# Two graph-attention edge loops: 40 steps in a loop turn instead of 8, with the block and tile numbers still loaded eight at a time

**Trace summary.** How to read it: one execution, slowest core, us unless ns; L and a number is a source line. 1 busy time by engine, 2 the same in 40 slices (tenths; PEclk the granted TensorE clock), 3 DMA queues, 4 the chain that set the end, 5 groups by cost and what they waited for, 6 DMA issues and landing times.

```text
span 3752.2 us, 89886 instructions
## 1 busy us (share of the span) xinstructions
PE 3256.2 (87%) x16822; PEld 2611.1 (70%) x16823; DVE 2704.5 (72%) x9076; ACT 2666.2 (71%) x8154; POOL 1947.2 (52%) x1958
## 2 busy tenths in 40 slices
PE   3899999999999998796999999999999724599993
PEld 2788888888888887575777777777776524366662
DVE  4488888888888887785888888888888797112112
ACT  1399999999999997535999999999998523121210
POOL 1176666666666663035777777777774025211110
PEclk9999999999999999998999999999999855799997
DMA  5265555555555553006666666666664453121215
GB/s 133 72 146 136 136 136 136 136 136 136 136 136 136 136 136 80 11 0 169 155 151 153 151 151 152 152 151 152 151 152 102 85 139 90 54 87 64 75 54 147
DMA packets 306981, 450.94 MB, mean 120 GB/s; under 512 B 53204, under 2 KB 244869, under 8 KB 306922
## 3 DMA queue, kind: packets, MB, share of 16 engines
q0 software_dynamic: 94336, 247.57, 26.1%
q1 hardware_dynamic: 212586, 202.75, 22.7%
HBM read 399.95 MB, written 49.87 MB: 120 GB/s over the span
## 4 chain that ended last, share of the span: by engine, by line
PE 50%; issue 17%; DVE 16%; DVEq 6%; ACT 4%; SPq 3%; DMA 2%; POOL 1%; ACTq 1%; POOLq 0%
PE ps L919 12%; PE ps L885 9%; PE ps L1015 6%; PE ps L1005 6%; DVE zs L1305 4%; PE ps L864 4%; PE ps L899 3%; PE ps L895 3%; PE ps L907 2%; PE ps L926 2%; DVE zs L1288 2%; DVEq L1248 2%; PE ps L839 1%; DVE nlog L1288 1%; ACT ST L747 1%
## 5 line engine op out<-in xcount | busy, mean ns | idle before, releaser
L635 POOL DMA_INDIRECT xj<-xl_table,src_step x1760 | 1727.4, 981 | 736.7 <-issue 418.0
L919 PE MATMUL ps<-XR,ST 128*128 x3520 | 956.6, 394 | 98.8 <-ACT ST L747 70.5
L885 PE MATMUL ps<-xj,Es 128*125 128x258 f32 x3520 | 917.6, 383 | 4.5 <-ACT Es L717 2.1
L1288 DVE CUSTOM_DVE_ANT_0 zs<-zs,att_relu 128x256 f32<-128x256 f32 x1760 | 782.1, 481 | 9.6 <-ACT zs L711 4.3
L919 PEld LDWEIGHTS ps<-XR,ST 128*128 128x128 f32 x3520 | 600.8, 190 | 246.7 <-issue 199.1
L885 PEld LDWEIGHTS ps<-xj,Es 128*125 128x125 f32 x3520 | 621.3, 188 | 103.6 <-DVE HD L1263 22.7
L1305 DVE TENSOR_TENSOR zs<-xj,ps 128x514 f32<-128x514 f32 x880 | 602.2, 684 | 69.9 <-PE ps L919 57.7
L1263 DVE SCALAR_TENSOR_TENSOR HD<-HD,resc,ps 125x258 f32 x880 | 423.4, 481 | 266.1 <-PE ps L885 194.8
L711 ACT ACTIVATE zs<-zs 128x512 f32<-128x512 f32 x880 | 545.7, 620 | 27.1 <-issue 13.1
L724 ACT ACTIVATE mpos<-dst_b,node_off 125x256 f32<-125x256 f32 x880 | 438.9, 499 | 30.6 <-DMA ST<-ea_rows 30.4
L1279 DVE CUSTOM_DVE_ANT_0 mk<-mpos,ps,old_min 125x256 f32<-125x256 f32 x880 | 419.9, 477 | 46.4 <-issue 17.9
(11 more groups left out here) (243 smaller groups left out, 4010.8 us busy)
## 6 DMA issues: line engine op xcount, KB each, us to landing
dst_b<-dst_rows SPq DMA_DIRECT2D x880, 128.0 KB
xj<-xl_table,src_step POOLq DMA_INDIRECT x1760
XR<-in_L_ffn_w SPq DMA_DIRECT2D x16, 1024.0 KB, 7.8
ST<-ea_rows SPq DMA_DIRECT2D x880, 2.0 KB
xl_table<-XL SPq DMA_DIRECT2D x10, 1128.8 KB
tok_buf<-mpos SPq DMA_DIRECT2D x1, 7869.0 KB
XR<-tok_buf SPq DMA_DIRECT2D x8, 903.0 KB
y_tok<-mpos SPq DMA_DIRECT2D x1, 6144.0 KB
```

The lines of the kernel that those rows point to most:

```text
L635: g.indirect_dma_start(xj[:, s, u, :], None, xl_table[l], bass.IndirectOffsetOnAxis(src_step[:, u, k:k + 1], 0)).then_inc(s_xj[s], 16)
L885: mm = t.matmul(ps[0:PB, 6, 0:WT], Es[:, s, u, :], xj[:, r, u, :], start=u == 0, stop=u == G - 1)
L919: mm = t.matmul(ps[:, 2 * s + u, 0:W], ST[:, r, u * P:(u + 1) * P], XR[:, bass.ds(blocks[j], 1), :].rearrange("p o w -> p (o w)"), start=T ...
L1288: return v.tensor_tensor_reduce(zs[:, s, u, 0:D], zs[:, s, u, 0:D], att_relu[:, :], 1.0, zs[:, s, u, D:W], ALU.mult, ALU.add, nlog[:, r, u ...
```

**Starting point.**

| what | value |
|---|---|
| median of 3 runs | 3752.55 us |
| the profiled execution's own time, and its span | 3754.45 us, 3752.2 us |
| busy share of the span | PE 87%, VectorE 72%, ScalarE 71%, GpSimd 52% |
| first and last addition of `xj` (L1305), 440 in each layer | 187.2 us, 2883.8 us |
| idle time of PE before L919, released by ScalarE's L747 | 70.5 us |
| instruction fetches in the whole trace | queue 14: 43 packets, 0.35 MB; queue 8: 16 packets, 0.26 MB |
| issue to landing of a DMA | `y_tok<-XR,xj` 2.4 us, `Wlr<-in_L_gnn_Wl` 3.2 us |

**Task.**

```python
def _gatv2(x, src, dst, eattr, Wl, Wr, We, att, b, n):
    xl = x @ Wl
    xr = x @ Wr
    ee = eattr @ We
    xj = xl[src]
    h = jax.nn.leaky_relu(xj + xr[dst] + ee, SLOPE)
    logits = h @ att
    m = jax.ops.segment_max(logits, dst, n)
    ex = jnp.exp(logits - m[dst])
    denom = jax.ops.segment_sum(ex, dst, n)
    alpha = ex / denom[dst]
    out = jax.ops.segment_sum(xj * alpha[:, None], dst, n)
    return out + b
...
h = _gatv2(x, src, dst, eattr, Wl1, Wr1, We1, att1, b1, n)
h = _prelu(_bn_train(h, g1, beta1), a1)
h = _gatv2(h, src, dst, eattr, Wl2, Wr2, We2, att2, b2, n)
h = _bn_train(h, g2, beta2)
return _prelu(residual + h, a2)
```

**Change tried.** The body of the loop holds 40 steps instead of 8, so 10 turns a layer follow the 40 written-out steps, where there were 54 after 8. The loads of block and tile numbers stay as they were, eight numbers each at every eighth step, now inside the turn as well. VectorE and ScalarE keep the 40 block numbers of a turn in registers. No arithmetic, transfer or wait between engines changes.

```diff
-    UN = 8
+    UN = 40
+    BL = 8
     LAG = 5
-    assert STEPS % UN == 0
+    assert STEPS % UN == 0 and UN % BL == 0
...
                 for k, j in periods(sp, STEPS, UN, 0):
-                    if j == 0:
+                    if j % BL == 0:
                         _, tiles = nc.values_load_multi_w_load_instructions(
-                            tile_of[0:1, bass.ds(k, UN)], engines=SP_ONLY, min_val=0, max_val=T - 1,
+                            tile_of[0:1, bass.ds(k, BL)], engines=SP_ONLY, min_val=0, max_val=T - 1,
                             skip_runtime_bounds_check_because=IN_RANGE)
...
-                    sp.dma_start(dst_b[:, s, :], dst_rows[bass.ds(tiles[j] * TE, TE)].partition_broadcast(P)).then_inc(s_row[s], 16)
+                    sp.dma_start(dst_b[:, s, :], dst_rows[bass.ds(tiles[j % BL] * TE, TE)].partition_broadcast(P)).then_inc(s_row[s], 16)
...
                 for k, j in periods(act, STEPS, UN, LAG):
                     if j == 0:
                         held = [act.snap(r, min_val=0, max_val=NB - 1) for r in old] if not (isinstance(k, int) and k == 0) else None
-                        if live(k, 0, STEPS):
-                            _, blocks = nc.values_load_multi_w_load_instructions(
-                                block_of[0:1, bass.ds(k, UN)], engines=ACT_ONLY, min_val=0, max_val=NB - 1,
-                                skip_runtime_bounds_check_because=IN_RANGE)
+                        blocks = []
+                    if j % BL == 0 and live(k, 0, STEPS):
+                        _, more = nc.values_load_multi_w_load_instructions(
+                            block_of[0:1, bass.ds(k, BL)], engines=ACT_ONLY, min_val=0, max_val=NB - 1,
+                            skip_runtime_bounds_check_because=IN_RANGE)
+                        blocks.extend(more)
...
-                        if j == 0:
+                        if j % BL == 0:
                             _, blocks = nc.values_load_multi_w_load_instructions(
-                                block_of[0:1, bass.ds(k, UN)], engines=PE_ONLY, min_val=0, max_val=NB - 1,
+                                block_of[0:1, bass.ds(k, BL)], engines=PE_ONLY, min_val=0, max_val=NB - 1,
                                 skip_runtime_bounds_check_because=IN_RANGE)
```

More of the change, by code:

```diff
@@ L492, in _ @@
                         sp.wait_ge(s_sT, k - 3)
-                    sp.dma_start(dst_b[:, s, :], dst_rows[bass.ds(tiles[j] * TE, TE)].partition_broadcast(P)).then_inc(s_row[s], 16)
-                    sp.dma_start(ST[PB:PB + 2, s, :], ea_rows[:, bass.ds(tiles[j] * TE, TE)]).then_inc(s_row[s], 16)
+                    sp.dma_start(dst_b[:, s, :], dst_rows[bass.ds(tiles[j % BL] * TE, TE)].partition_broadcast(P)).then_inc(s_row[s], 16)
+                    sp.dma_start(ST[PB:PB + 2, s, :], ea_rows[:, bass.ds(tiles[j % BL] * TE, TE)]).then_inc(s_row[s], 16)
                 if l == 0:
@@ L919, in _ @@
                             mm = t.matmul(ps[:, 2 * s + u, 0:W], ST[:, r, u * P:(u + 1) * P],
-                                          XR[:, bass.ds(blocks[j], 1), :].rearrange("p o w -> p (o w)"), start=True, stop=True)
+                                          XR[:, bass.ds(blocks[j % BL], 1), :].rearrange("p o w -> p (o w)"), start=True, stop=True)
                         mm.then_inc(s_z, 1)
@@ L1246, in _ @@
                         held = [dve.snap(r, min_val=0, max_val=NB - 1) for r in old] if not (isinstance(k, int) and k == 0) else None
[L1247 to L1250, removed]
+                        blocks = []
+                    if j % BL == 0 and live(k, 0, STEPS):
+                        _, more = nc.values_load_multi_w_load_instructions(
+                            block_of[0:1, bass.ds(k, BL)], engines=DVE_ONLY, min_val=0, max_val=NB - 1,
+                            skip_runtime_bounds_check_because=IN_RANGE)
+                        blocks.extend(more)
                     def block_at(lag):
```

**Effect.** New time over old: 1.002, so close to no change.

The changed kernel takes 3762.5 us, the median of 18 runs, against 3753.3 us for the kernel before in as many: a ratio of 1.002 with a 95% interval of 1.0013 to 1.0028. It is slower by 0.2%. The profiled execution took 3769.4 us, the longest of the 18, with a span of 3766.5 us, so the losses read from it may be a little over the typical ones.

The account below looks back on a forecast made before the run. TensorE, busy without a gap, was taken to set the first layer's 2.78 us step. From 3752.5 us, 57 us saved at turn starts and 41 us lost at jumps gave 3736.5, say 3736 us; range 3685 to 3785 us.

Parts of the forecast that it names:

- A turn's start costs more than its share of the steps: At turn starts of the first layer: a boundary costs 1.12 us, with much the same assumed in the second layer.
- The saving, 0.65 us for each of 88 starts: At the 88 removed turn boundaries, 44 a layer: 0.65 us of 1.12 us saved at each, 57 us.
- the time without any stall: Whole kernel if no backward jump waits for a fetch: near 3695 us.
- TensorE's own load would stay exposed in part: At loads in mid-turn: VectorE's hides behind the last addition, TensorE's only in part; 0.65 us of 1.12 us saved.
- The jump waits for a fetch if the body is too long to be kept: At 18 backward jumps, 9 a layer: each waits for a fetch if 40 steps are too many to keep; likely, 41 us.
- 2.3 us for each jump: At each of 18 backward jumps: fetches of 2.4 and 3.2 us less little slack, about 2.3 us each, 41 us.
- The way to the slower side: At jumps and turn starts: fetches over 4 us, stalls following each other, loads still exposed, 3789 us; slower by over 0.2%: 0.30.

**Why the prediction was wrong.**

The main cause of the measured outcome: at each of the 18 backward jumps of the 40-step turns VectorE and ScalarE stand still for instructions, and this costs about 4.9 us a jump, 89 us in all, more than the 77 us that the long turns save. With a hint that tells the jump's target ahead, and nothing else changed, the kernel took 3688.8 us instead of 3762.5 us; its two edge loops took 2361.7 us, those of the changed kernel 2450.3 us and those of the kernel before 2438.5 us.

The prediction was 3736 us: 57 us saved at turn starts, 41 us lost at jumps. The measured 3762.5 us lies inside its range of 3685 to 3785 us, but on the other side of 3752.55 us. Both terms were too small, the saving by 20 us and the loss by 48 us, and the two errors partly cancel: with the loss alone put right the sum would have been 3784 us, at the edge of the range.

- **A turn's start costs more than its share of the steps: right.** It was read as 1.12 us in the first layer and taken as the same in the second. The distance between additions 40 steps apart, five turns of before, was 116.9 us in the first layer and 105.0 us in the second, and with the hint 113.2 and 102.0 us. With four fewer starts that is 0.92 and 0.75 us saved for each.
- **The saving, 0.65 us for each of 88 starts: too small, and on the safe side.** The loops of the kernel with the hint are 76.8 us shorter than before, 0.87 us a start; the prediction put the time without any stall near 3695 us, and that kernel took 3688.8 us. The prediction held that TensorE's own load would stay exposed in part. Little of any load does: in the first layer, 37 steps between two jumps of the kernel with the hint take 103.6 us with four sets of loads among them, where 37 plain steps of 2.78 us would take 102.9 us, about 0.2 us a set. VectorE's load begins 0.3 us ahead of the step's last addition instead of 0.5 us behind its start. A part that was not in the sum came from the other engines' turn starts, probably TensorE's: with only TensorE and SyncE at 40 steps the kernel took 3738.5 us, against 3756.4 us for the kernel before on the same chip.
- **The jump waits for a fetch if the body is too long to be kept: right.** The trace has 441 instruction packets instead of 59, and with the jump's target told ahead the pause is gone: VectorE goes on 0.6 us after its branch instead of 3.8 us. At 8 steps in a turn VectorE's gap is 0.3 us; at 40 VectorE and ScalarE pause, for 2.4 to 5.1 us, and TensorE does not (0.3 to 0.4 us); at 88 it does too, for 4.7 to 5.4 us. How many instructions an engine keeps was not measured.
- **2.3 us for each jump: this is the step that failed.** It took the 2.4 and 3.2 us of two other transfers as the length of the wait, set slack of the engines against it, and put nothing for what follows the wait. Measured, a jump costs 4.9 us. The gap from VectorE's branch to its next instruction is 3.4 to 5.1 us, and there is next to no slack: against the kernel with the hint the step across the jump is 3.45 us longer in both layers on average. In the plain step of before (669.43 to 672.21 us) ScalarE was busy for all of the 2.78 us, as TensorE was. Why the wait is longer than the transfers it was priced by stays open: between VectorE's branch at 643.1 us and its next instruction at 646.9 us two packets of 8 KB moved on the instruction queues, from 644.6 and 645.1 us on, and took 0.5 and 0.3 us.
- **What the sum left out: TensorE's clock.** While VectorE stood still, TensorE had nothing to do for 3.02 us before L888 and 0.51 us before L898, and then its clock fell. The windows of the changed kernel around the jump at 643 us (columns: stretch, its us, busy time of PE, PEld, DVE, ACT, POOL, then the granted clock, DMA share, GB/s):

```profile
643.00:650.00 7.00, 3.98 (x23) 2.99 (x21) 2.54 (x10) 3.01 (x11) 2.64 (x3) 1.00 0.64 152
650.20:657.40 7.20, 6.89 (x25) 6.06 (x26) 3.61 (x13) 4.76 (x15) 2.72 (x3) 0.53 0.24 53
657.40:664.40 7.00, 7.00 (x46) 6.26 (x46) 6.06 (x24) 6.69 (x22) 4.48 (x6) 1.00 0.51 110
```

The changed kernel's timeline there (start us, duration us; in brackets the engine's idle time just before and what ended it):

```profile
648.32 0.48 DVE L1268 SCALAR_TENSOR_TENSOR HD<-HD,resc,ps 125x258 f32 x1 [4.37 <-issue]
648.86 1.14 PE L888 MATMUL ps<-xj,Es 128*125 128x258 f32 x4 [3.02 <-DVE HD L1268]
...
650.51 0.76 PE L898 MATMUL ps<-ident,nlog 128*125 128x128 f32 x2 [0.51 <-DVE nlog L1293]
...
654.36 1.93 PE L888 MATMUL ps<-xj,Es 128*125 128x258 f32 x4
...
658.60 1.03 PE L888 MATMUL ps<-xj,Es 128*125 128x258 f32 x4
```

For 7.2 us the granted clock is 0.53 on average, and 0.50 from 650.6 to 657.2 us, and the four matmuls of L888 take 1.93 instead of 1.03 us. The clock fell so behind each of the 18 jumps of the changed kernel, and behind none in the kernel with the hint. That makes the two steps behind a pause long: 4.14 and 4.05 us in the first layer on average, where the kernel with the hint has 2.84 and 3.02 us, and 3.58 and 3.23 us against 2.78 and 2.58 us in the second. So of the loss at a jump the pause itself is about 3.45 us, and the steps behind it 2.3 us in the first layer and 1.5 us in the second; some tenths come back within the turn. That these later steps are the clock's doing is read from traces, and not from a kernel that kept the clock up: with VectorE alone back at 8 steps in a turn (3790.3 us) only ScalarE's pause was left, and the three pauses of 18 behind which the clock stayed at 1.00 were followed by a step of 2.82 to 2.87 us, the fifteen behind which it fell by one of 3.65 to 5.12 us.

- **The way to the slower side was half right.** It asked for fetches over 4 us (4.5 us a jump) and for exposed loads that still cost most of a start, so that 0.5 us of each would be saved; together they gave 3789 us. The first is close to the measured 4.9 us a jump, though part of that is the clock, which it did not name; the second did not happen. With the sizes read from the traces the sum is 3753.3 + 89 - 77 = 3765 us, beside a measured 3762.5 us; that only shows that the reading adds up, since the sizes come from the same kernels.

**What to carry to other kernels.**

The longer loop body saved one turn's start for each turn that it removed, 0.87 us here, and with 40 steps in it paid 4.9 us for each backward jump: price both and count the turns before choosing a length. To see whether a body is too long, look at the time from the branch to the loop's next instruction on each engine, 0.3 us on VectorE at 8 steps and 3.4 to 5.1 us at 40; more instruction packets are a sign, but with the hint 365 of them cost no wait. The hint for the jump's target took the second term away here (3688.8 us), and the loads spread over the turn, VectorE's begun 0.3 us ahead of its step's last addition, cost about 0.2 us a set. When one engine's pause leaves TensorE without work, add to its price what TensorE loses behind it at the lower clock (0.53 over 7.2 us behind one jump): here 1.5 to 2.3 us on top of 3.45 us.

**What the runs showed of the hardware.**

- The wait for instructions at a backward jump was 2.4 to 5.3 us on VectorE and ScalarE and 4.7 to 5.4 us on TensorE at its six jumps with 88 steps in a turn. On VectorE and ScalarE it shows as a gap between the branch and the next instruction, on TensorE as the branch's own duration.
- SyncE waits too, but at 40 steps only in the first layer: 3.5 to 4.5 us at its nine jumps there and at most 0.3 us at the nine of the second layer, in all three kernels that have it at 40 steps without the hint. In the changed kernel its jump at 636.1 us stands 7.0 us ahead of VectorE's; with VectorE and ScalarE back at 8 steps its waits were followed by no long step.
- The traces record 287 SyncE instructions from one jump to the next in the first layer, where it waits, and 252 in the second, where it does not. VectorE and ScalarE have 704 to 787 at 40 steps and wait, 148 to 163 at 8 steps and do not. TensorE, weight loads included, has 1215 and 1695 at 40 steps and does not wait, 2667 and 3723 at 88 and waits. Whether the number alone decides, or also where a body lies in memory, was not tested.
- Fetches of a straight run cost nothing that shows: 11 packets moved on the instruction queues from 657.4 to 750 us in the changed kernel, inside one turn, and inside the 40-step turns the plain step of the first layer is 2.78 us, as before; with 88 steps in a body the median is the same.
